# Graph attention on 8192 nodes: each node's edge to itself added from SBUF, five edge blocks per tile, and a new order of the last packs

**Trace summary.** How to read it: one execution, slowest core, us unless ns; L and a number is a source line. 1 busy time by engine, 2 the same in 40 slices (tenths; PEclk the granted TensorE clock), 3 DMA queues, 4 the chain that set the end, 5 groups by cost and what they waited for, 6 DMA issues and landing times.

```text
span 861.0 us, 17433 instructions
## 1 busy us (share of the span) xinstructions
PE 457.5 (53%) x6062; PEld 439.7 (51%) x6062; DVE 490.2 (57%) x2058; ACT 174.5 (20%) x313; POOL 441.0 (51%) x422
## 2 busy tenths in 40 slices
PE   0456534455665535545555645545566685565643
PEld 0455424455655535545555545535566675565643
DVE  5642138541865368642865277644875878377652
ACT  1131203212222212221221212121322222212210
POOL 1252303642665537650664537650767567457473
PEclk9995556666666666676666666676676677757666
DMA  8999999999999999999999999999999999999521
GB/s 238 403 395 399 387 405 404 393 397 395 392 392 390 397 380 386 399 379 373 383 388 382 390 391 386 394 389 361 370 370 367 346 370 376 363 336 297 134 54 33
DMA packets 127475, 305.26 MB, mean 355 GB/s; under 512 B 11511, under 2 KB 53399, under 8 KB 127376
## 3 DMA queue, kind: packets, MB, share of 16 engines
q1 hardware_dynamic: 105072, 273.75, 85.5%
q0 software_dynamic: 13600, 26.21, 9.5%
q10 hardware_dynamic: 8720, 4.20, 1.7%
HBM read 299.69 MB, written 8.65 MB: 358 GB/s over the span
## 4 chain that ended last, share of the span: by engine, by line
DMA 84%; SPq 7%; DVE 2%; PE 2%; issue 2%; POOL 1%; ACT 0%; POOLq 0%; DVEq 0%; ACTq 0%
DMA ring<-in_adj 82%; SPq L417 5%; DMA x_all<-in_x 1%; POOL gathered L469 1%; SPq L366 1%; PE ps_edge L565 1%; DVE of_target L868 0%; PE ps_edge L510 0%; DVE edge_rows L829 0%; PE ps_edge L580 0%; SPq L394 0%; DMA gathered<-node_table,src_idx 0%; PE ps_misc L501 0%; POOLq L139 0%; PE ps_sum L580 0%
## 5 line engine op out<-in xcount | busy, mean ns | idle before, releaser
L469 POOL DMA_INDIRECT gathered<-node_table,src_idx x384 | 405.4, 1056 | 329.4 <-DVE src_idx L1021 179.9
L522 PE MATMUL ps_codes<-pack_w,ring 128*128 128x22 bf16 x4096 | 127.1, 177 | 289.0 <-DMA ring<-in_adj 283.1
L522 PEld LDWEIGHTS ps_codes<-pack_w,ring 128*128 128x128 bf16 x4096 | 118.8, 101 | 301.7 <-DMA ring<-in_adj 228.7
L565 PE MATMUL ps_edge<-row_steps,of_target 128*128 128x149 f32 x768 | 177.7, 415 | 16.3 <-ACT of_target L728 16.3
L565 PEld LDWEIGHTS ps_edge<-row_steps,of_target 128*128 128x128 f32 x768 | 166.6, 295 | 17.5 <-ACT of_target L728 17.5
L909 DVE MAX8 top_code<-codes 128x8 f32<-128x352 f32 x64 | 30.4, 516 | 126.2 <-ACT codes L680 109.0
L580 PE MATMUL ps_sum<-gathered,edge_rows 128*128 128x132 f32 x744 | 94.6, 287 | 6.7 <-DVE gathered L1047 6.7
L580 PEld LDWEIGHTS ps_sum<-gathered,edge_rows 128*128 128x128 f32 x744 | 92.9, 201 | 6.9 <-DVE gathered L1047 6.9
L737 ACT COPY edge_rows<-ps_edge 128x894 f32<-128x894 f32 x64 | 57.9, 905 | 142.8 <-PE ps_edge L565 142.8
L1047 DVE TENSOR_TENSOR gathered<-gathered 128x1536 f32<-128x1536 f32 (+1 forms) x33 | 56.4, 1710 | 1.1
L728 ACT ACTIVATE of_target<-const_sb,row_steps 128x768 f32<-128x768 f32 x64 | 56.5, 927 | 1.1
(11 more groups left out here) (125 smaller groups left out, 523.2 us busy)
## 6 DMA issues: line engine op xcount, KB each, us to landing
ring<-in_adj SPq DMA_DIRECT2D x96, 2048.0 KB
ring<-in_adj SPq DMA_DIRECT2D x16, 1536.0 KB
ring<-in_adj SPq DMA_DIRECT2D x32, 512.0 KB
ring<-in_adj SPq DMA_DIRECT2D x16, 1024.0 KB
ring<-in_adj SPq DMA_DIRECT2D x32, 256.0 KB
gathered<-node_table,src_idx POOLq DMA_INDIRECT x384, 2.6
out<-z_out ACTq DMA_DIRECT2D x31, 128.0 KB, 6.9
node_table<-gathered POOLq DMA_DIRECT2D x12, 264.0 KB, 7.0
```

The source lines that it names most:

```text
L469: pool.indirect_dma_start(gathered[:, u, b, 0:ROW], None, table[:, :], bass.IndirectOffsetOnAxis(src_idx[:, u, b:b + 1], 0), bounds_check= ...
L522: last = pe.matmul(ps_codes[:, n // TWO % STAGES, at_code:at_code + CPC], halves[:, s, t, b, :, 1], pack_w[:, t, :], start=(t == 0), stop= ...
L565: last = pe.matmul(ps_edge[:, 2 * b + e // 3, (e % 3) * LW:(e % 3 + 1) * LW], of_target[:, b, e * P:(e + 1) * P], row_steps[:, u, b, ROW_A ...
```

**Old kernel.**

| | before |
|---|---|
| median of 3 runs | 862.11 us (858.66 to 863.43) |
| the profiled execution, time / span | 862.76 us / 861.0 us |
| busy: TensorE / VectorE / ScalarE / GpSimd | 457.5 / 490.2 / 174.5 / 441.0 us |
| DMA, mean over the span | 305.26 MB, 355 GB/s |
| granted TensorE clock, mean | 0.684 of full speed |
| gathers | 384, 405.4 us busy on GpSimd |
| chain that ended last | DMA 84%, of it adjacency into the ring 82% |

**Computes.**

```python
h = maximum(layernorm(x), 0)                        # x: (8192, 128)
hp = (h @ weight.T).reshape(n, 4, 32)               # 4 heads of 32
a_src, a_dst = sum(hp * att_src, -1), sum(hp * att_dst, -1)
C = a_src[None, :, :] + a_dst[:, None, :]
tau = adj.T[..., None] * exp(maximum(0.2 * C, C))   # nonzero on edges only
att = tau / sum(tau, axis=1, keepdims=True)
z = einsum('mnh,nhf->mhf', adj.T[..., None] * att, hp)
out = x + z.reshape(n, 128) + bias
```

**Change tried.** The projected rows of all nodes stay in SBUF (`h_all`), and the table is written from there. Once it is written, GpSimd multiplies each row by the node's weight for itself, in place. VectorE compares the decoded sources with the node's own table row (`is_own`), strikes it out of the list, and keeps whether it was there (`own_flag`); ScalarE scales the rows of the pair by that flag (`scale_own`); TensorE adds them with a product by the identity ahead of the edge blocks. There are five edge blocks per tile instead of six. The weights stand in the first four columns of `gathered`, in place of the gathered logits, and not behind the rows. The result is written over `h_all` and stored from there. ScalarE copies the spread edges in two instructions per tile, and the two marks of a pair are separated by the exponentials. The packs of the last chunks are placed differently among the work of the last pairs.

```diff
-BLOCKS = 6
+BLOCKS = 5
+BANK_BLOCKS = 3
...
-                   (16, 18, 18, 19), (19, 20, 21, 21), (21, 23, 23, 24), (24, 26, 26, 27),
-                   (27, 29, 30, 31), (31, 32, 32, 33), (33, 34, 35, 36))
+                   (16, 17, 17, 17), (17, 19, 19, 20), (20, 22, 22, 22), (22, 24, 24, 24),
+                   (24, 29, 29, 29), (29, 31, 31, 31), (31, 33, 33, 33))
+    LAST_PACKS = (33, 34, 36)
...
+        h_all = sb("h_all", [P, T, ROW])
+        own_flag = sb("own_flag", [P, 2, PAIR])
... # GpSimd: start phase
+            nc.gpsimd.memset(gathered[:, :, :, :].rearrange("p u n c -> p (u n c)"), 0.0).then_inc(S["gathered_zeroed"], 1)
...
+                pool.dma_start(table[bass.ds(g * TABLE_BLOCK, BLOCK), :].rearrange("(a p) c -> p a c", p=P),
+                               h_all[:, bass.ds(g * PG, PG), :]).then_inc(S["rows_in"], 16)
+            pool.wait_ge(S["rows_in"], 16 * GROUPS)
             pool.wait_ge(S["gap_in"], 16)
+            pool.wait_ge(S["self_exp"], 1)
+            nc.gpsimd.tensor_scalar(h_all[:, :, 0:HEADS], self_logit, MOST, None, ALU.min).then_inc(S["self_weight"], 1)
+            pool.wait_ge(S["self_weight"], 1)
+            for k in range(X_PARTS):
+                tiles = slice(k * T // X_PARTS, (k + 1) * T // X_PARTS)
+                rows = h_all[:, tiles, HEADS:].rearrange("p t (h c) -> p t h c", c=FO)
+                nc.gpsimd.tensor_tensor(rows, rows, h_all[:, tiles, 0:HEADS].unsqueeze(3)
+                                        .to_broadcast([P, T // X_PARTS, HEADS, FO]), ALU.mult).then_inc(S["own_rows"], 1)
... # TensorE: sum_edges
-                for k, block in enumerate(range(own.start, own.stop)):
-                    b, e = k // BLOCKS, k % BLOCKS
-                    last = pe.matmul(sums[:, b * VAL:(b + 1) * VAL], edge_rows[:, at.pair % EDGE_BUFFERS, block, C_HOT:LW],
-                                     gathered[:, u, block, HEADS:], start=(e == 0), stop=(e == BLOCKS - 1))
+                pe.wait_ge(S["own_scaled"], q + (1 + n))
+                for k in range((own.stop - own.start) // BLOCKS):
+                    pe.matmul(sums[:, k * ROW:(k + 1) * ROW], ident, own_rows, start=True, stop=False)
+                    for e in range(BLOCKS):
+                        last = pe.matmul(sums[:, k * ROW:(k + 1) * ROW], edge_rows[:, at.pair % EDGE_BUFFERS, block, C_HOT:LW],
+                                         gathered[:, u, block, :], start=False, stop=(e == BLOCKS - 1))
... # TensorE: the last pair
             last = here[-1]
+            pack_taper(LAST_PACKS[0], LAST_PACKS[1])
             steps(last, 0)
+            pack_taper(LAST_PACKS[1], LAST_PACKS[2])
             spread(last, 0)
+            sum_edges(lagged(last, 2))
             steps(last, 1)
             spread(last, 1)
-            sum_edges(lagged(last, 2))
             sum_edges(lagged(last, 1))
... # ScalarE
+            act.wait_ge(S["self_logit"], 2)
+            nc.scalar.activation(self_logit, self_logit, ACT.Exp).then_inc(S["self_exp"], 1)
+            act.wait_ge(S["own_rows"], 1)
...
+                    last = nc.scalar.activation(rows, rows, ACT.Copy, scale=own_flag[:, u, b:b + 1])
+                last.then_inc(S["own_scaled"], 1)
...
-                nc.scalar.copy(edge_rows[:, at.pair % EDGE_BUFFERS, b * BLOCKS:(b + 1) * BLOCKS, :].rearrange("p (k b) c -> p k b c", k=2),
-                               edge_view(ps_edge[:, 2 * b:2 * b + 2, :])).then_inc(S["edges_kept"], 1)
+                for k in range(2):
+                    count = min(BANK_BLOCKS, BLOCKS - k * BANK_BLOCKS)
+                    at_block = b * BLOCKS + k * BANK_BLOCKS
+                    last = nc.scalar.copy(edge_rows[:, at.pair % EDGE_BUFFERS, at_block:at_block + count, :],
+                                          edge_view(2 * b + k, count))
+                last.then_inc(S["edges_kept"], 1)
...
                     if c == 0:
+                        keep_steps(at)
+                        mark_edges(at, 0)
                         if s is None or s >= 2:
                             exponentials(lagged(at, 2))
-                        keep_steps(at)
+                        mark_edges(at, 1)
+                        if s == 1:
+                            act.wait_ge(S["own_rows"], X_PARTS)
+                        scale_own(at)
... # VectorE: decode
+                found = cand[:, tiles].rearrange("p b k s -> p b (k s)")
+                st.mark(v.tensor_tensor(is_own[:, tiles, :], found, own_row[:, own_tiles(at, part)].unsqueeze(2)
+                                        .to_broadcast([P, count, BITS * SLOTS]), ALU.is_equal))
+                st.wait(dve)
+                st.mark(v.scalar_tensor_tensor(found, is_own[:, tiles, :], 0.5, found, ALU.is_lt, ALU.mult))
+                st.mark(v.tensor_reduce(own_flag[:, u, tiles], is_own[:, tiles, :], AX_X, ALU.max))
+                v.tensor_tensor(least_code[:, tiles], least_code[:, tiles], top_code[:, tiles, 0], ALU.min)
... # VectorE: the last pair
-            decode(last, find_codes(last, 0), 0)
+            found = find_codes(last, 0)
             pick_sources(lagged(last, 1))
-            decode(last, find_codes(last, 1), 1)
+            decode(last, found, 0)
             logits(lagged(last, 2))
             finish(lagged(last, 3))
             weigh(lagged(last, 2))
+            decode(last, find_codes(last, 1), 1)
```

More of the change, by code:

```diff
@@ L80, with const_layout @@
     pair: int
-def const_layout(n_codes):
-    widths = [("minus_before", P), ("offset_step", P), ("row_step", P), ("edge", EDGES), ("slot", SLOTS), ("edge_of", BLOCKS), ("pack", ROWS * CPC)]
+def const_layout(n_codes, n_tiles):
+    widths = [("minus_before", P), ("offset_step", P), ("row_step", P), ("edge", EDGES), ("slot", SLOTS), ("edge_of", BLOCKS), ("pack", ROWS * CPC), ("own", n_tiles)]
     at, cols = 0, {}
@@ L127, in gat_kernel @@
     IN_FLIGHT = 2
-    E_STEPS, TILE_STEPS = 25, 17
+    E_STEPS, TILE_STEPS = 28, 20
     EDGE_BUFFERS = 4
@@ L177, in gat_kernel @@
         over_lists = sb("over_lists", [P, PAIR])
-        least_degree = sb("least_degree", [P, PAIR])
+        least_code = sb("least_code", [P, PAIR])
         over_bits = sb("over_bits", [P, PAIR, SLOTS])
@@ L209, in gat_kernel @@
         gap_rows = codes[0:BLOCKS_IN, 1].rearrange("p b c -> p (b c)")[:, 0:(TABLE_BLOCK - BLOCK) * ROW]
[L210 to L216, removed]
+        self_logit = edge_rows[:, 2].rearrange("p a b -> p (a b)")[:, 0:T * HEADS].rearrange("p (t h) -> p t h", h=HEADS)
         ring_flat = ring[:, :, :].rearrange("p a b -> p (a b)")
@@ L247, in gat_kernel, with edge_view @@
         ps_misc = psum("ps_misc", [P, 512])
-        def edge_view(ap):
-            return ap[:, :, 0:3 * LW].rearrange("p k (b c) -> p k b c", c=LW)
+        def edge_view(bank, count):
+            return ps_edge[:, bank, 0:count * LW].rearrange("p (b c) -> p b c", c=LW)
         names = (
@@ L258, in gat_kernel @@
             "att_zeroed att_ready projection_ready projection_kept moments_ready before_ready root_ready root_done rstd_ready "
-            "gap_zeroed gap_in normed turned relued projected rows_kept halves_kept rows_free biased "
+            "gap_zeroed gap_in normed turned relued projected rows_kept halves_kept rows_in biased self_logit self_exp self_weight own_rows own_scaled "
             "packed codes_kept codes_free decode degree_ready offset_done steps_kept first_found of_target_ready edges_spread edges_kept "
             "place_steps idx_ready gathered0 gathered1 gathered_last logit_added logit_ready tau_ready tau_masked weighted "
-            "summed rden_ready z_scaled z_ready z_stored0 z_stored1 z_last_stored "
+            "summed rden_ready z_scaled z_ready z_stored gathered_zeroed "
             "over_zeroed over_ready ones_ready over_summed flag_ready "
@@ L271, in gat_kernel @@
         ring_in = [sem(f"ring_in{k}") for k in range(RING)]
-        rows_in = [sem(f"rows_in{w}") for w in range(ROW_BUFFERS)]
         x_in = [sem(f"x_in{k}") for k in range(X_PARTS)]
@@ L284, in gat_kernel, with keep_half @@
         edge_of = const_sb[:, cols["edge_of"][0]:cols["edge_of"][1]]
+        own_row = const_sb[:, cols["own"][0]:cols["own"][1]]
         pack_f = const_sb[:, cols["pack"][0]:cols["pack"][1]]
-        def keep_half(copy, g, w, k):
+        def keep_half(copy, g, k):
             got = ps_edge[:, k, 0:2 * EXT].rearrange("p (a c) -> p a c", c=EXT)
[L290 to L294, removed]
+            tiles = slice(g * PG + 2 * k, g * PG + 2 * k + 2)
+            copy(h_all[:, tiles, :], got[:, :, 0:ROW])
+            return copy(alpha_dst[:, tiles, :], got[:, :, ROW:EXT])
         def lagged(at, lag):
@@ L311, in tile_blocks, with pair_tiles, own_tiles @@
             return slice(0, NB) if part is None else slice(part * BLOCKS, (part + 1) * BLOCKS)
+        def pair_tiles(q):
+            return slice(q * PAIR, q * PAIR + PAIR) if isinstance(q, int) else bass.ds(q * PAIR, PAIR)
```

(103 more changed lines are left out.)

21 lines of the change are left out of this document (8 added, 13 removed).

**Outcome.** The edit saved 1.3% of the run time.

The changed kernel took 849.97 us in the median of four runs (847.03 to 852.19), beside 860.61 us of the kernel before: a ratio of 0.987, 95% interval 0.984 to 0.990. Timed again together with the first experiments it took 848.06 us beside 859.63 us. The kernel is faster, by 10.6 and 11.6 us in the two timings, and not by the 19.5 us of the sum. Single runs of one kernel spread over 5 to 7 us, so terms are taken from medians, and single traces show where they come from.

What follows compares the result with a forecast made beforehand. The prediction took the kernel to wait for memory traffic until the last adjacency chunk lands. Its terms gave 862 - 12 - 8.5 + 1 = 842.5 us, predicted as 843 us, 8 times in 10 between 834 and 853 us.

Steps and rivals of the forecast that it cites:

- the sum: Whole kernel: 862 - 12 - 8.5 + 1 = 842.5 us, predicted as 843 us.
- 12 us for gathered bytes: Until the last adjacency chunk lands: removing 4.33 MB of gathered table rows gives the adjacency queue 12 us.
- 8.5 us for the tail: Behind the last adjacency chunk: 5.5 us from fewer gathers and 3 us from packs moved back, together 8.5 us gained.
- minus 1 us for the start: At the start: GpSimd's products of projected rows, estimated at 20.5 us, are mostly hidden by the ring and cost 1 us.
- its two ways: Adjacency stream, pricing the 4.33 MB removed: 13.5 us by share of queue time, 11.4 us by plain bytes.
- the ring hides most: At the start: first sources are wanted only about when GpSimd multiplies, so most is hidden and 1 us is lost.
- 5.5 us for four fewer gathers back to back: Tail: twenty last gathers at 1.39 us each take 27.8 us instead of 33.3 us, a gain of 5.5 us.
- 3 us because the last packs no longer hold up the spread before them: Tail: with the packs moved back, the first of the last gathers can start earlier, counted as 3 us.
- ScalarE's split copies and scalings and TensorE's added product: Added work on these two engines, said to meet idle time and given no term in the total.
- the estimate from the smaller instruction: Start: GpSimd's products of 8192 elements per partition, estimated at 20.5 us from 512 elements in 1.28 us.

Runs made afterwards that it cites:

- the first experiments: Changed kernel repeated (848.06 us), and variants of it: without GpSimd's own-row products (843.99 us), gathers put back in the stream (858.93 us), old tail order (847.18 us).

**Why the sum promised too much gain.**

The prediction was 843 us, 8 times in 10 between 834 and 853; measured were 849.97 us, 7 us off and on the side of less gain. The direction and the main mechanism were right. The sum had three terms: 12 us for gathered bytes, 8.5 us for the tail (the time after the last adjacency chunk), minus 1 us for the start. The first came out; the other two were mis-sized, both to the same side, and nothing made up for them. The kernel before also came out at 860.61 us and not at the 862 us that the sum began from, which brought the measured time 1.5 us nearer to 843.

**The main cause of the gain is the gathers in the stream, mostly their bytes.** Putting 60 gathers with 4.06 MB back beside the adjacency loads, with the tail as changed, made the kernel 10.9 us slower, 858.93 against 848.06 us, with an uncertainty of about 2 us. The prediction took 12 us for 64 gathers with 4.33 MB, between 13.5 us by queue time and 11.4 us by plain bytes (11.3 when worked out again). But four of the 64 run behind the last chunk; for the 60 its two ways give 12.6 and 10.6 us. The match is closer than the mechanism. The same 60 gathers with nearly every row out of range, so that the queue moved 0.04 MB and not 4.06, still cost 2.4 us, which the prediction did not count; moving the rows then costs about 8.5 us, less than either way gives. A price of the bytes that was too high and a price of the instructions that was left out roughly cancel, so the closeness of the total is partly luck. The reading behind it: an adjacency stream that keeps the DMA engines at a share of 1.01 to 1.05 leaves little room beside it. The Trainium skill ("SBUF — State Buffer", "Summary: rules for kernel authors") gives about 358 GB/s to reckon HBM transfers with; this trace goes above it, with 406 GB/s from 120 to 150 us of the kernel before and 360 over the whole span after.

**The start was mis-sized: 4.1 us against 1 us.** The prediction said that the ring hides most of GpSimd's products of the projected rows with their weights. It took them for a load on GpSimd alone, 20.5 us long; they are shorter, 14.43 us, but they stop VectorE. VectorE's short two-input instructions took 3.56 us each while a product ran, 0.19 us otherwise, so the first source lists came 11 us late, and TensorE waited 15.77 us instead of 4.47 and packed nothing, with the four ring buffers full. The ring did hide most of these 11 us, but not all: from 120 to 150 us the stream fell from 406 to 379 GB/s. With the products left out it stayed at 405 GB/s, the last 96 loads began 3.0 us earlier, and the kernel took 843.99 us, 4.1 us less, with an uncertainty of 2.5 us. The Trainium skill ("SBUF — State Buffer", "Who interferes with whom") says that VectorE and GpSimd share a port pair under an exclusive lock and that the second to come blocks for the whole instruction, a VectorE instruction with two SBUF inputs among them if GpSimd's reads SBUF too. The trace agrees: 3.56 us for one such instruction beside 14.43 / 4 = 3.6 us for one product. The searches before them (FIND_INDEX8, whose eight values are loaded by an instruction of their own) ran at 0.52 us during the first product as elsewhere, which the page expects as well for one input.

**The tail was mis-sized: about 5 us against 8.5 us.** By subtraction, 11.6 us of gain, less 10.9 for the sixty gathers, plus 4.1 for the start, leaves 4.8 us. Of the prediction's two parts, the first, 5.5 us for four fewer gathers back to back, is 3.0 us in the trace: 31.9 us from first to last before and 28.9 after, since the last ten now wait 2.1 us for their source list. Four empty gathers added there cost 3.9 us in the trace and 4.5 us in the median, too near to the 5.2 us of the prediction for the times alone to decide. The second part, 3 us because the last packs no longer hold up the spread before them, did not come: with the old order of the tail, all else as changed, the kernel took 847.18 us against 848.06. The reordering only moved the wait. The loads end some 3 us earlier, but the last packs now stand behind the spread and the sums of the pair before, VectorE waits 14.0 us for their codes, and the last gathers begin at 808.8 us in the new order and 808.7 us in the old.

**What stays open.** The tail's 5 us is a difference of medians, uncertain by some 2.5 us; it was not measured by a run of its own. Single traces in the old order give 7.2 us: 53.9 us from the last landing to the end before, 46.6 us in the changed kernel with the old order. Of these 4.4 us lie between the first and the last of the last gathers, the four that are gone, and 2.4 us behind the last one. VectorE's added comparisons, 0.7 us in each pair (140.16 to 140.86 us in the first), are part of the chain of the tail and were not taken away alone. ScalarE's split copies and scalings and TensorE's added product, which the prediction counted as nothing, were not isolated either, nor was it settled whether the 2.4 us of the empty gathers are GpSimd's instructions or their packets.

**What to carry to other kernels.**

Where one stream fills the DMA engines, price another queue's bytes at the rate of the stream; here that gave 10.6 us for a measured 10.9 us, good to about 2 us, with some 2.4 us of it due to the gathers and not to their rows. When work is moved to GpSimd, look at what VectorE does in those microseconds, and at who waits for VectorE: here a long GpSimd product delayed not one engine but two, and the ring of buffers hid most of the delay but not all. A reordering that unblocks one engine is worth nothing if the same pack is then queued behind other work; count the new chain to its end before counting a gain.

**What the runs showed of the hardware that was not expected.**

VectorE's instructions with 32 elements per partition took 3.56 us instead of 0.19 us beside GpSimd's products of 2048 elements, 19 times as long. One of them, the conversion at L992 with one data input, 0.17 us otherwise, took 3.66 us, so two data inputs are not needed for an instruction to be held up. GpSimd's product of 2048 elements took 3.6 us, 1.8 ns for an element, while its addition of 512 elements took 1.28 us before, 2.5 ns for an element: the estimate from the smaller instruction was 42% too high. Gathers whose rows are nearly all out of range still count as packets (1920 for 60 gathers) and in the profile's HBM reads (4.06 MB), but they added nothing to the queue's bytes (0.04 MB) or to its time (8.1% of 850.3 us, against 8.1% of 847.9 us without them), and cost the kernel 2.4 us.
